# A decoder layer on one core: the opening's loads, dummy products and router fold rearranged

## The chip, the cores and the metric

The kernel runs on 1 core of one Trainium2 chip. The metric is the device time of one execution in microseconds (us); the number to forecast is the median of such runs. The engines of the core are TensorE (PE in the profile; its weight loads are PEld), VectorE (DVE), ScalarE (ACT), GpSimd (POOL) and SyncE (SP), which here only issues transfers.

## The reference, cut to what matters

```python
def reference(x, ctx_1024, mask_BxS2_bk0, L0_attn_Wq, ..., L0_ffn_b2):
    x = x + _L0_attn_ref(_layernorm(x, axis=-1), L0_attn_Wq, L0_attn_Wk, L0_attn_Wv)
    x = x + _L0_xattn_ref(_layernorm(x, axis=-1), ctx_1024, mask_BxS2_bk0, ...)
    x = x + _L0_ffn_ref(_layernorm(x, axis=-1), L0_ffn_w_red, L0_ffn_wg, ...)
    return x
```

x is 32 x 112 x 256, float32: 32 sequences of 112 tokens. The self attention has 16 heads of 16 columns and no mask. The cross attention attends from 4 query heads of 64 columns to a context of 375 rows with one key and value head; it normalises both sides with an RMS norm whose scale the kernel folds into the weights, turns queries and keys by rotary tables, and masks the context rows. The last part is a router with 8 experts:

```python
    red = x @ w_red
    wg_n = wg / jnp.maximum(jnp.linalg.norm(wg, axis=1, keepdims=True), 0.0001)
    logits = red @ wg_n.T
    gates = jax.nn.softmax(logits, axis=1)
    idx = jnp.argmax(gates, axis=1)
```

and the expert's two products with a GELU between them. Since logits are x times (w_red times wg_n transposed), the kernel multiplies the two small matrices once: that product, 256 x 8, is called the router's fold here (`wlog`).

## The kernel before, in words

One program per engine, written out by hand; the engines meet in named semaphores. Each engine's instructions run in the order in which they stand.

The first stage is a software pipeline over the 32 sequences. `iteration(i)` of each engine works on up to six sequences at once: N = i + 2 (normalise and transpose x), S = i + 1 (queries, keys, values, scores and exponentials of the self attention), C = i (products of probabilities and values, keys and values of the context, cross queries), L = i - 1 (the cross attention proper), R = i - 2 (router logits) and Q = i - 3 (places in the experts' lists). In the text "pass i" is `iteration(i)`; the opening is all that lies before pass 1: the setup, pass -1 (S and N alone) and pass 0 (no L, R, Q). The second stage, from about 640 us, runs 35 tiles of 128 tokens through their experts, after a few products of the identity with itself (L737).

The steps of the opening, with the lines of the profile:

- SyncE issues the loads (L301 to L308), in this order: ident (for transposes), misc (small tables, among them the mask that spreads the queries over heads), wqk, wv, x of sequence 0, the rotary tables, wxq, wkv, wo, wred, token, the RMS scale, wg, b1; then the context rows of sequence 0, x of sequence 1, the transposed context of sequence 0 (`context_rows`, `tokens`, `context`). The context rows and x of the next sequences follow as their buffers come free. Then come three stores that fill the experts' lists and two spare row blocks in memory (L345 to L347), from tiles that VectorE has prepared (`empty_ready`).
- VectorE fills constants (L1173 to L1182, `ones_ready`), waits for the first four loads, takes the statistics of sequence 0 (`stats1`, L967 and L970), GpSimd computes one over the standard deviation (`rstd1`, L1318 and L1320), VectorE applies both (`apply1`, L974).
- TensorE turns the normalised rows (`x_turn`, helper line L409), ScalarE copies them out of PSUM (helper line L762), TensorE multiplies them by wqk (`qk`, L453).
- ScalarE copies the keys out, VectorE spreads the queries over heads (`q_expand`, L1007), TensorE computes a rough bf16 score (`self_max`, L482) of which VectorE takes the row maxima (`self_max`, L1033), GpSimd puts them on diagonals (`diag`, L1347). TensorE computes the float32 scores (`self_scores`, L513) and subtracts the maxima (`self_shift`, L519), ScalarE takes the exponential (`self_exp`, L823). TensorE computes the values (`v`, L460) and ScalarE copies them out.
- Between pass -1 and pass 0 VectorE folds the RMS scale into wxq and wkv (L1188 to L1191), divides wg by its norms (L1193 to L1199, with GpSimd at L1392 and L1394), TensorE turns wred and wg (L677, L678), VectorE copies them (L1202, L1203), and prepares `tri`, `base` and the fill tiles (L1204 to L1208). TensorE waits for the copies (`setup_dve`).
- Pass 0 begins on TensorE with `self_pv` (probabilities times values, L560). After it TensorE multiplies the fold (L683), VectorE copies it (L1213), and TensorE waits for this copy before pass 1, whose first products are a cross maximum (`cross_max`, L500).

Of the kernel before, what the change touches and what calls it, by code (L numbers as in the profile page):

```python
# [74 lines left out]
def decoder(nc, a, out):  # L75
    with ExitStack() as ctx:
# [190 lines left out]
        def s(name):  # L267
            if name not in S_:
# [4 lines left out]
                 "ones_ready", "weights_ready", "setup_dve", "setup_pe", "setup_pool", "setup_act",  # L273
# [25 lines left out]
        def _(sp):  # L299
            for dst, name in ((ident[:], "ident"), (misc[:], "misc"), (wqk, "wqk"), (wv, "wv")):  # L300
                sp.dma_start(dst, a[name]).then_inc(Z["ld_const"], 16)  # L301
            sp.dma_start(x[:, 0, :], a["x"][0]).then_inc(Z["ld_x"], 16)
            for dst, name in ((ropeq, "ropeq"), (ropek, "ropek"), (wxq, "wxq"), (wkv, "wkv"),
                              (wo, "wo"), (wred, "wred"), (token[:], "token")):
                sp.dma_start(dst, a[name]).then_inc(Z["ld_w"], 16)
            sp.dma_start(small[:, 0:2], a["rms"]).then_inc(Z["ld_w"], 16)
            sp.dma_start(small[0:E, 16:32], a["wg"]).then_inc(Z["ld_w"], 16)
            sp.dma_start(b1[:], a["b1"]).then_inc(Z["ld_bias"], 16)  # L308

# [12 lines left out]
            def tokens(b):  # L322
                sp.wait_ge(Z["ld_x"], 16 * b)
                sp.dma_start(x[:, b, :], a["x"][b]).then_inc(Z["ld_x"], 16)


# [12 lines left out]
            context_rows(0)  # L339
            tokens(1)  # L340
            context(0)
# [64 lines left out]
        def _(pe):  # L406
# [209 lines left out]
            pe.wait_ge(Z["ld_const"], 16 * 4)  # L616
            pe.wait_ge(Z["ones_ready"], 1)
            def iteration(i, N_on=True, S_on=True, C_on=True, L_on=True, R_on=True, Q_on=True):
# [55 lines left out]
            iteration(-1, C_on=False, L_on=False, R_on=False, Q_on=False)  # L674
            pe.wait_ge(Z["weights_ready"], 1)
            for c in range(KC):
                turn(wredT_ps[:, c, :], wred[:, c, :], P, HD)  # L677
            turn(wgT_ps, small[0:E, 32:48], E, HD).then_inc(Z["setup_pe"], 1)  # L678
            pe.wait_ge(Z["setup_dve"], 1)
            iteration(0, L_on=False, R_on=False, Q_on=False)  # L680
            pe.wait_ge(Z["act_kxT"], 1)
# [77 lines left out]
        def _(act):  # L759
# [141 lines left out]
            act.wait_ge(Z["ones_ready"], 1)  # L901
            x_copy(0)
# [60 lines left out]
        def _(dve):  # L963
# [219 lines left out]
            dve.wait_ge(Z["ld_const"], 16 * 4)  # L1183
            stats1(0)
            apply1(0)
            iteration(-1, C_on=False, L_on=False, R_on=False, Q_on=False)
# [314 lines left out]
```

## Time and profile before

| | |
|---|---|
| median of 3 runs | 921.11 us (920.72 to 921.13) |
| the profiled execution's own time | 920.49 us |
| its span | 918.7 us |
| busy: PE, PEld, DVE, ACT, POOL | 860.9, 715.2, 531.0, 456.9, 348.2 us |
| TensorE's granted clock over the span | 0.975 of full speed |

The span is the time from the first to the last recorded instruction; the execution's own time has about 1.8 us more around it. Busy time counts instructions that do work, not waits, branches or transfers being issued. A line can be a helper's: all transposes carry L409, all plain copies of ScalarE L762. Float32 products are recorded as two passes each, so qk's eight products appear as sixteen.

### The profile page before, as it was taken

To read this page: it belongs to the slowest core of one execution; us is meant where nothing else is said; L and a number is where in the kernel's file an instruction comes from. 1 tells how busy PE (TensorE), PEld (TensorE's weight loads), DVE (VectorE), ACT (ScalarE), POOL (GpSimd) and SP (SyncE) were. 2 spreads that over 40 slices of the span, in tenths; PEclk is the share of its full clock that TensorE was granted. 3 is DMA by queue.
4 is the path that set the end of the run, shared out by engine and by line. 5 is a ranking of instruction groups with operands and counts; after the bars stand their busy time and mean duration, and the time that the engine had idled before them with its cause. 6 is when DMAs were issued, how large, how long until landed. Compare 5 with 4: busy or idle time off the path is not lost.

```text
span 918.7 us, 25433 instructions
## 1 busy us (share of the span) xinstructions
PE 860.9 (94%) x7413; PEld 715.2 (78%) x7414; DVE 531.0 (58%) x1596; ACT 456.9 (50%) x1317; POOL 348.2 (38%) x495
## 2 busy tenths in 40 slices
PE   3799999999999999999999999974999999999993
PEld 2477778777877787778777877753899999999993
DVE  3567777877887787778777877744122222222221
ACT  1446555655565555555555555531354454454451
POOL 2333433443344334433443344321234434334431
PEclk9999999999999999999999999985999999999998
DMA  5223333343333333422222224331211111111110
GB/s 150 84 73 90 92 97 81 88 93 94 81 88 96 91 81 88 101 63 58 66 67 52 58 66 95 139 136 28 87 52 49 54 53 53 53 47 47 52 53 9
DMA packets 37915, 69.13 MB, mean 75 GB/s; under 512 B 11442, under 2 KB 23201, under 8 KB 37506
## 3 DMA queue, kind: packets, MB, share of 16 engines
q1 hardware_dynamic: 31826, 55.93, 23.0%
q0 software_dynamic: 6064, 12.89, 4.7%
q8 instruction: 13, 0.21, 0.1%
q14 instruction: 12, 0.10, 0.0%
HBM read 57.25 MB, written 12.46 MB: 76 GB/s over the span
## 4 chain that ended last, share of the span: by engine, by line
PE 91%; DVE 3%; issue 2%; ACT 1%; DMA 1%; POOL 1%; ACTq 0%; SPq 0%; DVEq 0%; POOLq 0%
PE pair L719 14%; PE bank L729 13%; PE bank L577 9%; PE bank L409 7%; PE bank L453 6%; PE pair L513 6%; PE pair L530 5%; PE bank L418 4%; PE bank L590 3%; PE pair L519 3%; PE bank L560 3%; PE pair L534 3%; PE bank L460 3%; PE bank L466 3%; PE pair L482 2%
## 5 line engine op out<-in xcount | busy, mean ns | idle before, releaser
L762 ACT ACTIVATE arena<-bank 128x224 f32<-128x224 f32 (+2 forms) x323 | 122.5, 390 | 142.8 <-PE bank L453 46.9
L719 PEld LDWEIGHTS pair<-arena 128*128 128x128 f32 x1120 | 130.4, 192 | 3.5 <-ACT arena L762 1.8
L719 PE MATMUL pair<-arena 128*128 128x128 f32 x1120 | 130.9, 276 | 1.3 <-ACT arena L762 1.3
L729 PE MATMUL bank<-mem,arena 128*128 x560 | 126.8, 380 | 1.5 <-ACT arena L941 1.5
L729 PEld LDWEIGHTS bank<-mem,arena 128*128 128x128 f32 x560 | 103.8, 190 | 14.4 <-issue 1.9
L941 ACT ACTIVATE arena<-pair,arena 128x128 f32<-128x128 f32 x280 | 76.0, 382 | 59.6 <-PE bank L729 57.9
L1318 POOL TENSOR_SCALAR arena<-arena 112x1 f32<-112x1 f32 x96 | 19.9, 207 | 221.0 <-DVE arena L970 218.4
L409 PE MATMUL bank<-ident,arena 112*128 112x112 f32 (+2 forms) x546 | 86.1, 272 | 14.5 <-DVE arena L974 10.8
L836 ACT ACTIVATE probx<-pair,arena 125x448 f32<-125x448 f32 x96 | 57.3, 631 | 74.3 <-PE pair L534 74.3
L1257 DVE COPY arena<-mem 128x1024 f32 x35 | 24.3, 694 | 114.4 <-PE pair L719 113.4
L823 ACT ACTIVATE mem<-pair 112x896 f32<-112x896 f32 x64 | 58.6, 917 | 55.3 <-PE pair L519 55.3
L577 PE MATMUL bank<-arena,probx 125*112 125x65 f32 x768 | 84.5, 268 | 0.8 <-ACT probx L836 0.8
L409 PEld LDWEIGHTS bank<-ident,arena 112*128 112x128 f32 (+2 forms) x546 | 64.3, 144 | 25.5 <-issue 16.0
L577 PEld LDWEIGHTS bank<-arena,probx 125*112 125x112 f32 x768 | 80.0, 182 | 3.2 <-ACT probx L836 1.4
L1347 POOL TENSOR_SCALAR_AFFINE_SELECT mem<-arena 112x896 bf16<-112x896 f32 x64 | 64.5, 1008 | 44.1 <-DVE arena L1033 24.5
L1417 POOL DMA_INDIRECT arena<-x_rows,index x35 | 33.7, 962 | 109.8 <-DVE index_r L1271 93.6
L762 ACT ACTIVATE arena<-mem 128x1024 f32 x35 | 37.0, 1057 | 75.5 <-PE pair L719 70.2
L1320 POOL TENSOR_TENSOR arena<-arena,neghalf 112x1 f32<-112x1 f32 x96 | 69.0, 719 | 8.0
L453 PE MATMUL bank<-arena,mem 128*128 128x112 f32 x512 | 66.4, 284 | 1.8 <-ACT arena L762 1.8
L1033 DVE TENSOR_REDUCE arena<-pair 112x8 f32<-112x896 f32 x64 | 66.9, 1088 | 0.5 <-PE pair L482 0.5
L453 PEld LDWEIGHTS bank<-arena,mem 128*128 128x128 f32 x512 | 61.4, 196 | 2.6 <-ACT arena L762 2.1
L513 PE MATMUL pair<-mem,arena 64*112 64x448 f32 x256 | 59.5, 586 | 3.7 <-DVE arena L1033 3.7
(141 smaller groups left out, 1514.8 us busy)
## 6 DMA issues: line engine op xcount, KB each, us to landing
arena<-in_ctx SPq DMA_DIRECT2D x32, 375.0 KB
ctxT<-in_ctxT SPq DMA_DIRECT2D x32, 375.0 KB, 3.1
mem<-in_w SPq DMA_DIRECT2D x20, 512.0 KB, 8.1
mem<-in_w SPq DMA_DIRECT2D x2, 3072.0 KB, 14.0
mem<-in_x SPq DMA_DIRECT2D x32, 112.0 KB, 7.3
x_rows<-arena SPq DMA_DIRECT2D x32, 112.0 KB, 1.9
x_rows<-mem SPq DMA_DIRECT2D x32, 112.0 KB, 1.9
arena<-in_b SPq DMA_DIRECT2D x1, 1024.0 KB, 5.4
```

Of the source, the lines that this page charges most:

```text
L409: return pe.transpose(dst, src, ident[0:rows, 0:rows])
L453: mm = pe.matmul(qk_ps[:, o, :], wqk[:, c, P * o:P * o + P], xnT[:, c, :], start=(c == 0), stop=(c == KC - 1))
L513: pe.matmul(V[c][0:T, n, 0:HQ * T], kT[rows, c, :], qexp[c][rows, :, :], start=True, stop=False)
L577: mm = pe.matmul(pvx_ps[:, g, :], probx[:, t, at:at + T], vx[:, t, :], start=(t == 0), stop=(t == KT - 1))
L719: mm = pe.matmul(hT_ps[odd][:, k, :], w1_now[:, c, P * k:P * k + P], xsT[:, c, :], start=(c == 0), stop=(c == KC - 1))
L729: mm = pe.matmul(y_ps, hidT[:, k, :], w2[:, e, FC + k, :], start=(k == 0), stop=(k == FC - 1))
L762: return act.activation(dst, src, ACT.Copy)
L823: act.activation(prob[:, HC * c:HC * c + HC, :].rearrange("p (a h) t -> p a (h t)", a=2), V[c][0:T, :, 0:4 * T], ACT.Exp, scale=HD ** -0.5 ...
L941: g = act.activation(hidT[:, k, :], hT_ps[odd][:, k, :], ACT.Gelu, bias=b1_now[:, k:k + 1])
L1033: dve.tensor_reduce(nm[:, HC * c:HC * c + HC].rearrange("p (a h) -> p a h", a=2), V[c][0:T, :, 0:4 * T].rearrange("p a (h t) -> p a h t", ...
L1320: pool.tensor_tensor(rs[:, n, 1:2], rs[:, n, 0:1], neghalf[0:T, 0:1], ALU.pow).then_inc(Z[r], 1)
L1347: pool.affine_select(neg_diag[:, HC * c:HC * c + HC, :], nm[:, HC * c:HC * c + HC].unsqueeze(2).to_broadcast([T, HC, T]), [[0, HC], [1, T] ...
```

## The change

The order of SyncE's loads is new: x of sequence 0 first, then ident, wqk, misc, token, wv, the RMS scale, wkv, wxq, then the context rows of sequence 0, x of sequence 1 and the transposed context; the rotary tables, wo, wred, wg and b1 come after these. The loads have several semaphores now, so that each engine waits for what it uses.

TensorE multiplies the tile of ones with itself into an unused PSUM region (`spin`): 28 times before its first transpose, 6 times before qk(0), 24 times after it, 36 times between the rough and the float32 scores. Nothing reads these products. ScalarE computes one small exponential as its first work. VectorE makes the fill tiles between its first statistics and the first `apply1`, for which it waits for the token table. `apply1(1)` and the fold of the RMS scale stand ahead of wg's squares; the rest of wg's norm, the turning of wred and wg and the copies are moved behind pass 0. GpSimd computes `rstd1(1)` ahead of the diagonals.

```diff
         @block.sync
-            for dst, name in ((ident[:], "ident"), (misc[:], "misc"), (wqk, "wqk"), (wv, "wv")):
-                sp.dma_start(dst, a[name]).then_inc(Z["ld_const"], 16)
-            sp.dma_start(x[:, 0, :], a["x"][0]).then_inc(Z["ld_x"], 16)
-            for dst, name in ((ropeq, "ropeq"), (ropek, "ropek"), (wxq, "wxq"), (wkv, "wkv"),
-                              (wo, "wo"), (wred, "wred"), (token[:], "token")):
-                sp.dma_start(dst, a[name]).then_inc(Z["ld_w"], 16)
...
+            sp.dma_start(x[:, 0, :], a["x"][0]).then_inc(Z["ld_x"], 16)
+            sp.dma_start(ident[:], a["ident"]).then_inc(Z["ld_const"], 16)
+            sp.dma_start(wqk, a["wqk"]).then_inc(Z["ld_qkv"], 16)
+            sp.dma_start(misc[:], a["misc"]).then_inc(Z["ld_misc"], 16)
+            sp.dma_start(token[:], a["token"]).then_inc(Z["ld_token"], 16)
+            sp.dma_start(wv, a["wv"]).then_inc(Z["ld_qkv"], 16)
+            sp.dma_start(small[:, 0:2], a["rms"]).then_inc(Z["ld_w"], 16)
+            for dst, name in ((wkv, "wkv"), (wxq, "wxq")):
+                sp.dma_start(dst, a[name]).then_inc(Z["ld_w"], 16)
+            context_rows(0)
+            tokens(1)
+            context(0)
+            for dst, name in ((ropeq, "ropeq"), (ropek, "ropek"), (wo, "wo"), (wred, "wred")):
+                sp.dma_start(dst, a[name]).then_inc(Z["ld_rest"], 16)
+            sp.dma_start(small[0:E, 16:32], a["wg"]).then_inc(Z["ld_rest"], 16)
+            sp.dma_start(b1[:], a["b1"]).then_inc(Z["ld_bias"], 16)
...
         @block.tensor
-            pe.wait_ge(Z["ld_const"], 16 * 4)
+            def spin(n):
+                for _ in range(n):
+                    pe.matmul(b7[:, 0:P], ones[:, :], ones[:, :], start=True, stop=True)
+
             pe.wait_ge(Z["ones_ready"], 1)
+            spin(28)
+            pe.wait_ge(Z["ld_const"], 16)
...
             x_turn(0)
-            iteration(-1, C_on=False, L_on=False, R_on=False, Q_on=False)
+            pe.wait_ge(Z["ld_qkv"], 32)
+            spin(6)
+            qk(0)
+            spin(24)
+            self_max(0, 0)
+            self_max(0, 1)
+            spin(36)
+            self_scores(0)
+            self_shift(0, 0)
+            self_shift(0, 1)
+            v(0)
+            x_turn(1)
             pe.wait_ge(Z["weights_ready"], 1)
+            iteration(0, L_on=False, R_on=False, Q_on=False)
+            pe.wait_ge(Z["act_kxT"], 1)
+            pe.wait_ge(Z["wg_ready"], 1)
             for c in range(KC):
                 turn(wredT_ps[:, c, :], wred[:, c, :], P, HD)
             turn(wgT_ps, small[0:E, 32:48], E, HD).then_inc(Z["setup_pe"], 1)
-            pe.wait_ge(Z["setup_dve"], 1)
-            iteration(0, L_on=False, R_on=False, Q_on=False)
-            pe.wait_ge(Z["act_kxT"], 1)
+            pe.wait_ge(Z["setup_dve"], 3)
...
         @block.scalar
             act.wait_ge(Z["ones_ready"], 1)
+            act.activation(small[0:1, 12:14], ones_f[0:1, 0:2], ACT.Exp)
             x_copy(0)
...
         @block.vector
-            dve.wait_ge(Z["ld_const"], 16 * 4)
             stats1(0)
+            dve.wait_ge(Z["ld_token"], 16)
+            dve.memset(zeros, 0.0)
+            dve.memset(empty[:, :, 1:2], 0.0)
+            dve.tensor_copy(empty[:, :, 0:1].bitcast(I32), token[:, B:B + 1].unsqueeze(1).to_broadcast([P, PER, 1]))\
+               .then_inc(Z["empty_ready"], 1)
             apply1(0)
-            iteration(-1, C_on=False, L_on=False, R_on=False, Q_on=False)
-            dve.wait_ge(Z["ld_w"], 16 * 9)
+            dve.wait_ge(Z["ld_misc"], 16)
+            q_expand(0, 0)
+            q_expand(0, 1)
+            stats1(1)
+            self_max(0, 0)
+            self_max(0, 1)
+            dve.wait_ge(Z["ld_w"], 16 * 3)
             link(dve.tensor_scalar(small[:, 2:4], small[:, 0:2], 1.0, None, ALU.add))
             for c in range(KC):
                 dve.tensor_scalar(wxq[:, c, :], wxq[:, c, :], small[:, 2 + c:3 + c], None, ALU.mult)
-                dve.tensor_scalar(wkv[:, c, :], wkv[:, c, :], small[:, 2 + c:3 + c], None, ALU.mult)
-
+                k = dve.tensor_scalar(wkv[:, c, :], wkv[:, c, :], small[:, 2 + c:3 + c], None, ALU.mult)
+            k.then_inc(Z["weights_ready"], 1)
+            apply1(1)
+            dve.wait_ge(Z["ld_rest"], 16 * 5)
             link(dve.tensor_tensor(small[0:E, 48:64], small[0:E, 16:32], small[0:E, 16:32], ALU.mult))
             link(dve.tensor_reduce(small[0:E, 5:6], small[0:E, 48:64], AX.X, ALU.add))
             dve.tensor_copy(small[0:E, 6:7], small[0:E, 5:6]).then_inc(Z["setup_norm"], 1)
+            dve.tensor_copy(tri[:], misc[0:T, 124:124 + T]).then_inc(Z["setup_dve"], 1)
+            dve.tensor_copy(base[:], misc[0:T, 44:52]).then_inc(Z["setup_dve"], 1)
+            iteration(0, L_on=False, R_on=False, Q_on=False)
             dve.wait_ge(Z["setup_pool"], 1)
...
-            dve.memset(zeros, 0.0)
-            dve.memset(empty[:, :, 1:2], 0.0)
...
-            iteration(0, L_on=False, R_on=False, Q_on=False)
             dve.wait_ge(Z["wlog_pe"], 1)
...
         @block.gpsimd
             rstd1(0)
-            iteration(-1, C_on=False, L_on=False, Q_on=False)
+            rstd1(1)
+            diag(0)
+            rstd_ctx(0)
             pool.wait_ge(Z["setup_norm"], 1)
```

## Rows read from the trace of the kernel before

**Rows 1.** The page, chain that ended last: shares by engine.

```profile
PE 91%; DVE 3%; issue 2%; ACT 1%; DMA 1%; POOL 1%; ACTq 0%; SPq 0%; DVEq 0%; POOLq 0%
```

**Rows 2.** Stretch of one pass: length, busy us (instructions) of PE, PEld, DVE, ACT, POOL.

```profile
118.40:136.70 18.30, 18.27 (x178) 14.30 (x180) 14.18 (x42) 10.23 (x29) 7.64 (x12) 1.00 0.35 88
```

**Rows 3.** Chain of waits, 0 to 62 us: start, us, what.

```profile
25.59 0.50 PE bank L409 x3
...
26.65 0.97 PE bank L560 x32
...
45.64 0.38 PE pair L500 x2
```

**Rows 4.** In order of time, 0 to 30 us: start, us, engine, line, operation.

```profile
1.70 0.42 SPq L301 DMA_DIRECT2D mem<-in_wqk  x1
...
2.64 0.43 SPq L302 DMA_DIRECT2D mem<-in_x  x1
...
6.90 0.43 DVE L967 BATCH_NORM_STATS2 arena<-mem 112x6 f32<-112x256 f32 x1 [4.59 <-DMA mem<-in_x]
...
8.74 0.41 DVE L974 TENSOR_SCALAR arena<-mem,arena 112x256 f32<-112x256 f32 x1 [1.12 <-POOL arena L1320]
...
10.09 1.28 ACT L762 ACT_TABLE_LOAD   x1 [9.96 <-PE bank L409]
...
11.80 3.75 PE L453 MATMUL bank<-arena,mem 128*128 128x112 f32 x16 [1.78 <-ACT arena L762]
...
19.82 3.33 PE L513 MATMUL pair<-mem,arena 64*112 64x448 f32 x8 [1.92 <-DVE arena L1033]
...
25.31 0.63 ACT L762 ACTIVATE arena<-bank 112x256 f32<-112x256 f32 x2
...
26.80 0.27 DVE L1206 MEMSET mem<- 128x256 f32 x1
...
27.25 0.21 DVE L1208 COPY mem<-token 128x233 int32<-128x233 int32 x1
```

**Rows 5.** DMA issues, 0.5 to 2.9 and 7.9 to 8.9 us: KB, us to landing.

```profile
mem<-in_wqk SPq DMA_DIRECT2D x1, 512.0 KB, 3.9
...
misc<-in_misc SPq DMA_DIRECT2D x1, 118.0 KB, 2.5
mem<-in_x SPq DMA_DIRECT2D x1, 112.0 KB, 4.2
...
mem<-in_x SPq DMA_DIRECT2D x1, 112.0 KB, 7.0
```

**Rows 6.** In order of time, 27 to 60 us (columns of rows 4).

```profile
27.56 2.04 PE L453 MATMUL bank<-arena,mem 128*128 128x112 f32 x16
...
32.75 0.42 PE L482 MATMUL pair<-arena,mem 64*112 64x112 bf16 x8 [1.41 <-DVE mem L1007]
...
36.70 3.33 PE L513 MATMUL pair<-mem,arena 64*112 64x448 f32 x8 [1.81 <-DVE arena L1033]
...
42.69 0.41 DVE L974 TENSOR_SCALAR arena<-mem,arena 112x256 f32<-112x256 f32 x1
...
50.37 0.60 PE L534 MATMUL pair<-neg_diagx,ones 112*125 112x224 bf16 x4
...
52.79 0.41 PE L534 MATMUL pair<-neg_diagx,ones 112*125 112x224 bf16 x2
...
56.95 1.76 PE L513 MATMUL pair<-mem,arena 64*112 64x448 f32 x8
```

**Rows 7.** Columns of rows 2; behind POOL the granted clock, DMA share, GB/s.

```profile
14.00:16.00 2.00, 1.55 (x8) 1.28 (x7) 0.02 (x1) 0.41 (x2) 0.00 (x0) 1.00 0.18 71
...
38.00:40.00 2.00, 2.00 (x7) 0.36 (x3) 0.50 (x1) 0.00 (x0) 1.83 (x4) 0.50 0.30 106
...
647.50:648.00 0.50, 0.50 (x6) 0.46 (x4) 0.00 (x0) 0.00 (x0) 0.00 (x0) 0.84 0.78 180
```

**Rows 8.** In order of time, 642 us: the fill products before the second stage.

```profile
642.71 5.28 PE L737 MATMUL pair<-ident 128*128 128x128 f32 x24 [8.15 <-DMA arena<-sorted_m]
```

More of the change, by code:

```diff
@@ L272, in decoder @@
         names = ["ld_const", "ld_w", "ld_x", "ld_ctxn", "ld_ctxT", "ld_mask", "ld_early", "ld_late",
-                 "ones_ready", "weights_ready", "setup_dve", "setup_pe", "setup_pool", "setup_act",
+                 "ones_ready", "weights_ready", "ld_qkv", "ld_misc", "ld_token", "ld_rest", "wg_ready", "setup_dve", "setup_pe", "setup_pool", "setup_act",
                  "pe_xT", "pe_x2T", "pe_qk", "pe_v", "pe_q", "pe_smax", "pe_qT", "pe_xmax", "pe_sexp", "pe_x3T",
@@ L299, in _ @@
         def _(sp):
-            for dst, name in ((ident[:], "ident"), (misc[:], "misc"), (wqk, "wqk"), (wv, "wv")):
-                sp.dma_start(dst, a[name]).then_inc(Z["ld_const"], 16)
-            sp.dma_start(x[:, 0, :], a["x"][0]).then_inc(Z["ld_x"], 16)
-            for dst, name in ((ropeq, "ropeq"), (ropek, "ropek"), (wxq, "wxq"), (wkv, "wkv"),
-                              (wo, "wo"), (wred, "wred"), (token[:], "token")):
-                sp.dma_start(dst, a[name]).then_inc(Z["ld_w"], 16)
-            sp.dma_start(small[:, 0:2], a["rms"]).then_inc(Z["ld_w"], 16)
-            sp.dma_start(small[0:E, 16:32], a["wg"]).then_inc(Z["ld_w"], 16)
-            sp.dma_start(b1[:], a["b1"]).then_inc(Z["ld_bias"], 16)
             def context(b):
@@ L337, in weights @@
                 sp.dma_start(mem[:, at], a["w"][:, at]).then_inc(Z["ld_early"], 16)
-            context_rows(0)
-            tokens(1)
-            context(0)
             context_rows(1)
@@ L1199, in _ @@
             dve.tensor_scalar(small[0:E, 32:48], small[0:E, 16:32], small[0:E, 9:10], None, ALU.mult)\
-               .then_inc(Z["weights_ready"], 1)
+               .then_inc(Z["wg_ready"], 1)
             dve.wait_ge(Z["setup_pe"], 1)
@@ L1203, in _ @@
             dve.tensor_copy(wgT[:], wgT_ps).then_inc(Z["setup_dve"], 1)
-            dve.tensor_copy(tri[:], misc[0:T, 124:124 + T]).then_inc(Z["setup_dve"], 1)
-            dve.tensor_copy(base[:], misc[0:T, 44:52]).then_inc(Z["setup_dve"], 1)
-            dve.memset(zeros, 0.0)
-            dve.memset(empty[:, :, 1:2], 0.0)
-            dve.tensor_copy(empty[:, :, 0:1].bitcast(I32), token[:, B:B + 1].unsqueeze(1).to_broadcast([P, PER, 1]))\
-               .then_inc(Z["empty_ready"], 1)
-            iteration(0, L_on=False, R_on=False, Q_on=False)
             dve.wait_ge(Z["wlog_pe"], 1)
```

## The prediction

> **What bounds the kernel now.** I read the page first, for its chain of waits: TensorE carries 91% of the span [rows 1]. The busy time by stretch then shows one full pass of the main loop at 18.27 us of products in 18.30 us [rows 2]. From pass 1 on nothing but TensorE counts, and what happens earlier can only move the start of that train. So the question is one number: when does TensorE issue the first product of pass 1? In the chain it is L500 at 45.64 us [rows 3]. All that the change touches lies before it, and I assume that everything behind it moves by as much as it does.
>
> I then read the first 57 us in order of time [rows 4, 6], with the DMA issues [rows 5] and the granted clock [rows 7], and cut the opening at three points: the start of qk(0), TensorE's first block of products (11.80 us); its end (15.55, 11.80 + 3.75); and the start of the first P·V products of pass 0 (L560, 26.65 us) [rows 3, 4].
>
> **To the start of qk(0).** Now VectorE's statistics wait for x's rows, fifth DMA on SyncE's queue, until 6.90; the normalisation runs at 8.74, and qk starts 3.06 us after that, 1.28 of which is ScalarE's table load [rows 4].
>
> x goes first. The second DMA of the queue, misc, about as large as x's rows, landed 2.5 us after its issue [rows 5]; x, issued first, some 0.9 us ahead of where wqk stands now (1.70 [rows 4]), lands by about 0.8 + 2.5 = 3.3 us, and the normalisation could follow 1.84 us later (6.90 to 8.74 now), at 5.1. But apply1(0) is queued on VectorE behind a new wait for the token table. Its DMA is the fifth issue, at about 2.64 us, behind x, ident, wqk and misc (112 + 64 + 512 + 118 KB). In the trace wqk lands at 1.70 + 3.9 = 5.60 with 694 KB up to its end and x at 2.64 + 4.2 = 6.84 with 1,062 KB [rows 4, 5]; the token's end is at 823 KB, by proportion 6.0 us. These two landings are also its bounds. Two fills and a copy follow it, 0.66 us (26.80 to 27.46) [rows 4]. So apply1(0) starts near 6.7, not 5.1: the token is what is late next. **Gain 2.0 us**, bounds 1.2 to 2.5.
>
> The early exponential moves the table load under that wait, where ScalarE idles: **gain 1.3**.
>
> Six dummy products stand between x's transposes and qk(0), while ScalarE copies for 0.4 us. At the lower clock they may overrun it: **loss 0.1**, bounds 0 to 0.4. wv now lands behind the token; a further 256 KB at the same pace (1.24 us for 368 KB) is 0.9 us, so 6.9, before the 8.5 at which qk(0) is due.
>
> **The clock.** The same sixteen passes of qk take 3.75 us at 11.80 and 2.04 us at 27.56 [rows 4, 6]; the scores block L513 takes 3.33 us at 19.82 and at 36.70, and 1.76 us at 56.95 [rows 4, 6]. Under the block at 36.70 the granted clock is shown, 0.50 of full speed at 38 to 40 us, the 1.2 GHz level [rows 7]. For 14 to 16 us the column reads 1.00 [rows 7], against these durations. I trust the durations, and take TensorE to be at 1.2 GHz from its first product until about 23 us; by the column the opening would already run at the upper level, the dummies could win nothing, and the sum would be the third case below, 918.5, instead of 916.1. The Trainium skill's page "TensorE: Matmul & The Clock Gate" (Part 1) says that the lower level is the default and that activity releases it. By that rule the opening starts at 1.2 GHz and the sum is 916.1; the durations agree with it, the column does not.
>
> What raised the clock: unbroken products from 19.82 to about 23.1, from 36.70 to 40.03 [rows 4, 6], and 24 unbroken fill products from 642.71, with the clock up just before 648, 5 us later [rows 7, 8]. What did not: the 3.75 us of qk(0) alone, since the scores behind it were still slow [rows 4]. In these three places the clock was up 3.3 to 5 us after the products had begun; I carry that over as it stands. The first 28 dummies (from about 2.4 us) last some 3 to 4 us and then TensorE idles until 7.4; I don't count on them. From x's transposes at 7.4 on the queue of dummies leaves no gap, so the rise falls between 10.7 and 12.4, inside or at the end of qk(0) (8.55 to 12.3 at the lower level). qk(0) thus saves between 0 and 1.7 (if the first burst did it); **I take 0.8**. The first scores block then runs wholly at the upper level: **gain 1.57** (3.33 - 1.76).
>
> **The price of the dummies.** In TensorE's order 24 + 36 dummies and self_max's two groups (2 x 0.42 [rows 6]) lie between the end of qk(0) and the scores, which now start 4.27 us after it (15.55 to 19.82), held by VectorE's maxima. They are hidden while 60 p + 0.84 is under 4.27, p under 0.057 us. No row shows a 128-column bf16 product by itself. From L534 (224 columns), two more products cost 0.19 us (0.60 - 0.41), 0.095 each or 0.054 for 128 columns [rows 6]; that is the lower bound. The upper one is L737's 0.22 (5.28 / 24) [rows 8], float32 at the lower clock. I take 0.065, close to the bf16 row: 60 x 0.065 + 0.84 = 4.74, **loss 0.4** (0 to 1.4 if p is 0.08).
>
> **From the scores to pass 0.** Now the values copy ends near 25.69 (half of L762's pair at 25.31) and self_pv could go at 25.75, but it waits for the router's fold until 26.65 [rows 3, 4]. With that gone: **gain 0.9**. Other jobs keep their cover: VectorE's folding of wxq and wkv and apply1(1) run under the scores; x's second rows, if they again take 7.0 us from an issue near 5.4, land at 12.4, before stats1(1) needs them at about 13.5; ctxT, issued 0.5 us behind them, has until kv(0) at about 23 [rows 5]. The small weights at the queue's end, issued by 9.2, come by about 16.2 if they take as long; VectorE asks for them near 17 and has no path work until pass 0's output at about 24. The fills sent to memory leave SyncE earlier, with nothing queued behind them that could go sooner.
>
> **The fold's new place.** Behind pass 0 TensorE turns three tiles (25.59), VectorE copies them, and TensorE goes on (26.65): 1.06 us in a row [rows 3]. There it stands between the last product of pass 0 and L683, on the chain. VectorE's normalisation ahead of it, three instructions on 8 rows, is covered: VectorE is through pass 0 at 43.1 (42.69 + 0.41 [rows 6]), 2.5 us ahead of L500, of which TensorE's fold and its copy take about 0.8. **Loss 1.06**, bounds 0.6 (the copies partly given back by pass 1) and 1.2. So the fold's move is a wash.
>
> **Sum.** 2.0 + 1.3 - 0.1 + 0.8 + 1.57 - 0.4 + 0.9 - 1.06 = 5.0 us. The profiled execution took 920.49 us, so 915.5; the median of the runs shown is 0.6 above it, so I forecast 916.1. The scores of pass 0 (36.70 at 0.50) I leave as slow as they are: the gap before them stays.
>
> **Rivals.**
> *Both clocks (914.4).* The first 28 dummies raise the clock for good (0.9 more), or the shifted pass 0 keeps it through its scores (1.57 more): 915.2 or 914.5, both 913.6. For it: a burst of 3 to 4 us ahead of qk(0) is near what raised it at 19.82. Against: the idle time after it, and the products in pass 0 stay as sparse as at 32 to 36 us.
> *The clock was not it (918.5).* The column is right, qk(0) is slow for another reason, and the dummies only cost: 2.0 + 1.3 - 0.1 - 0.4 + 0.9 - 1.06 = 2.6 gained. For it: the 1.00 at 14 to 16 us. Against: the factor of 1.8 to 1.9 is the same as at 36.70, where 0.50 is shown.
> *The dummies stand in the way (slower).* If a dummy costs L737's 0.22 us, the scores start 60 x 0.22 + 0.84 - 4.27 = 9.8 us late, against 5.4 gained elsewhere: 4.4 slower, 925.5. It decides from p = 0.147 on. Should the clock stay low throughout, p near 0.13 makes 4.4 late, both clock terms go, and it ends 1.3 slower at 922.4. For it: nothing else on the path is as long as 60 serial instructions. Against: every bf16 row is below 0.09 per 128 columns.
>
> **How the numbers follow.** The forecast case (915.2 to 917.2 by itself) gets 0.52, both clocks 0.20, the clock was not it 0.15, the dummies in the way 0.09 (0.05 of it within the bound below, 0.04 slower); 0.04 is left for a token later than bounded, halved between small gains and losses. About 0.2%, 1.84 us, is what a measurement of this kernel can tell from no change. So: faster 0.89, same 0.06, slower 0.05. The range has to reach both neighbours of the forecast case: 913.4 to 918.8.
>
> **What the changed profile would show.** L974 first at 6.7 us, behind the copy of the token; no table load between x's transposes and their copy; qk(0) starting near 8.5 and taking between 2.0 and 3.7 us; the first L513 block at 1.76 us, starting 4.3 to 4.8 us after qk(0)'s end; the first L560 block near 20.6; 1.1 us more between the last cross-maximum product of pass 0 and L683; L500 of pass 1 at 40.6 instead of 45.64; passes of 18.3 us as before. The prediction is wrong if that L500 comes at the same time as now, if the dummies run over 0.1 us each, or if a later stage does not move with the opening.

## The result and the profile after

The changed kernel takes 916.55 us (median of 6 runs, 915.92 to 918.70), the kernel before in the same rounds 921.12 us (6 runs, 920.55 to 922.55). The ratio is 0.9953, 95% interval [0.994, 0.9966]: 4.6 us faster. The profiled executions are 920.49 us before and 917.78 us after, so the profile of after shows one of its slower executions, 1.2 us above its median, and 2.7 us is what its lines have to add up to.

The opening of the changed kernel in order of time, the lines that answer to [rows 4] and [rows 6] (start and duration in us, engine, line, operation, tiles, count, and in brackets the idle time ahead with what ended it):

```profile
0.78 1.28 ACT L922 ACT_TABLE_LOAD   x1 [0.65 <-PEq L1519]
2.38 3.17 PE L621 MATMUL bank<-ones 128*128 128x128 bf16 x28 [2.38 <-DVE arena L1203]
5.82 0.27 DVE L1206 MEMSET mem<- 128x256 f32 x1 [2.15 <-DMA token<-in_token]
6.39 0.40 DVE L995 TENSOR_SCALAR arena<-mem,arena 112x256 f32<-112x256 f32 x1
7.72 2.04 PE L456 MATMUL bank<-arena,mem 128*128 128x112 f32 x16
9.60 1.50 PE L621 MATMUL bank<-ones 128*128 128x128 bf16 x24
11.89 2.18 PE L621 MATMUL bank<-ones 128*128 128x128 bf16 x36
13.41 0.43 DVE L988 BATCH_NORM_STATS2 arena<-mem 112x6 f32<-112x256 f32 x1 [2.01 <-DMA mem<-in_x]
14.04 2.09 DVE L1054 TENSOR_REDUCE arena<-pair 112x8 f32<-112x896 f32 x2
16.19 1.76 PE L516 MATMUL pair<-mem,arena 64*112 64x448 f32 x8 [2.11 <-DVE arena L1054]
30.64 3.33 PE L516 MATMUL pair<-mem,arena 64*112 64x448 f32 x8 [2.22 <-DVE arena L1054]
34.69 1.85 PE L469 MATMUL bank<-wxq,arena 128*112 128x256 f32 x4
40.91 0.61 PE L703 MATMUL bank<-arena 16*128 16x8 f32 x4 [0.58 <-DVE arena L1238]
41.79 0.38 PE L503 MATMUL pair<-arena 64*112 64x375 bf16 x2 [0.27 <-DVE arena L1240]
```

Lines have moved: `apply1` is L995 (was L974), `stats1` L988 (L967), qk L456 (L453), the scores L516 (L513), `self_pv` L563 (L560), `cross_max` L503 (L500), the maxima L1054 (L1033), the dummies L621. The normalisation starts at 6.39 right behind the token's fills, qk(0) at 7.72 and at the upper clock (2.04 us). But the scores start only at 16.19, 6.43 us after qk(0)'s end. TensorE was through with the 36 dummies at 14.07; it waited for VectorE's maxima, and these stood behind `stats1(1)`, which waited for x of sequence 1 until 13.41.

The chain of waits of the same execution, to be read against [rows 3] (start, length, what the time went to):

```profile
5.45 7.86 DMA mem<-in_x
13.41 0.44 DVE arena L988
...
15.05 1.09 DVE arena L1054
16.19 1.76 PE pair L516 x8
...
19.90 0.70 issue
20.60 0.97 PE bank L563 x32
...
30.64 3.33 PE pair L516 x8
...
39.92 0.43 PE bank L412 x3
40.37 0.41 DVE arena L1237
40.91 0.62 PE bank L703 x4
...
41.79 0.38 PE pair L503 x2
42.33 0.90 PE bank L563 x32
43.23 3.59 PE bank L456 x16
```

A transfer of 7.86 us heads the chain; before, the fold on VectorE stood ahead of L560. Between 39.92 and 41.79 lies the moved fold: turns, VectorE's copies, products, one more copy. And behind it qk of pass 1, at 43.23, takes 3.59 us, where the same chain has 1.97 for this block in pass 0.

The busy time by stretch says why (stretch; its length, then busy time of PE, PEld, DVE, ACT and POOL with instructions; granted clock, DMA share, GB/s):

```profile
8.00:10.00 2.00, 2.00 (x24) 2.00 (x24) 0.00 (x0) 0.20 (x1) 0.00 (x0) 1.00 0.90 219
30.00:32.00 2.00, 1.36 (x4) 0.77 (x6) 1.97 (x5) 0.00 (x0) 2.00 (x1) 0.50 0.59 164
34.00:36.00 2.00, 2.00 (x6) 1.43 (x7) 0.00 (x0) 0.92 (x1) 1.26 (x3) 0.50 0.02 6
44.00:45.00 1.00, 1.00 (x7) 1.00 (x6) 0.00 (x0) 0.00 (x0) 0.13 (x1) 0.50 0.00 0
```

The granted clock is 0.50, the 1.2 GHz level, under the scores of pass 0 (30 to 32 us), still under the cross queries (34 to 36), where L469 takes 1.85 us, and again in pass 1 (44 to 45). In before's trace it is 1.00 throughout this part of pass 1 (44 to 49 us there).

Both profiled executions, cut at five marks (us; the last column is what each piece gained):

| mark | before | after | gained in the piece |
|---|---|---|---|
| qk(0) starts | 11.80 | 7.72 | 4.08 |
| qk(0) ends | 15.55 | 9.76 | 1.71 |
| first `self_pv` of pass 0 | 26.65 | 20.60 | 0.26 |
| first product of pass 1 | 45.64 | 41.79 | -2.20 |
| P·V block of the cross attention in pass 5 | 127.41 | 125.26 | -1.70 |
| second stage, first block of products | 648.67 | 645.95 | +0.57 |
| span | 918.7 | 916.0 | -0.02 |

The opening up to pass 0 gained 6.05 us; passes 0 and 1 gave nearly all of 3.9 us back in this execution (of the last 1.70, 1.6 are lost by the scores of pass 1, at 54.72 against 56.95).

### The profile page after: what moved, and what is told of

It reads as the page before. It is cut to its first block, busy times and chain, and to the rows that moved or that the text cites. A ratio compares the mean times of both kernels' runs of the same rounds, so it can differ in the third digit from the quotient of the medians.

```text
span 916.0 us, 25621 instructions
## 1 busy us (share of the span) xinstructions
PE 866.4 (95%) x7507; PEld 719.4 (79%) x7508; DVE 532.8 (58%) x1596; ACT 457.9 (50%) x1318; POOL 356.1 (39%) x495
## 4 chain that ended last, share of the span: by engine, by line
PE 92%; DVE 3%; DMA 1%; issue 1%; ACT 1%; SPq 1%; POOL 0%; ACTq 0%; DVEq 0%; POOLq 0%
PE pair L739 14%; PE bank L749 13%; PE bank L580 9%; PE bank L456 7%; PE bank L412 7%; PE pair L516 6%; PE pair L533 5%; PE bank L421 4%; PE pair L522 3%; PE bank L593 3%; PE bank L563 3%; PE bank L463 3%; PE bank L469 3%; PE pair L537 3%; PE pair L485 2%; PE pair L503 2%
## 5 line engine op out<-in xcount | busy, mean ns | idle before, releaser
L1345 POOL TENSOR_SCALAR arena<-arena 112x1 f32<-112x1 f32 x96 | 34.3, 357 | 217.5 <-DVE arena L991 215.0
L412 PE MATMUL bank<-ident,arena 112*128 112x112 f32 (+3 forms) x546 | 85.7, 271 | 5.6 <-issue 1.3
L412 PEld LDWEIGHTS bank<-ident,arena 112*128 112x128 f32 (+3 forms) x546 | 64.4, 144 | 17.4 <-issue 7.9
L1054 DVE TENSOR_REDUCE arena<-pair 112x8 f32<-112x896 f32 x64 | 66.9, 1088 | 0.9 <-PE pair L485 0.9
L1347 POOL TENSOR_TENSOR arena<-arena,neghalf 112x1 f32<-112x1 f32 x96 | 63.8, 665 | 8.0
L456 PE MATMUL bank<-arena,mem 128*128 128x112 f32 x512 | 66.3, 284 | 0.1
L516 PE MATMUL pair<-mem,arena 64*112 64x448 f32 x256 | 57.9, 572 | 4.3 <-DVE arena L1054 4.3
L456 PEld LDWEIGHTS bank<-arena,mem 128*128 128x128 f32 x512 | 61.3, 196 | 0.8 <-issue 0.5
```

Of the source, the lines that this page charges most:

```text
L412: return pe.transpose(dst, src, ident[0:rows, 0:rows])
L456: mm = pe.matmul(qk_ps[:, o, :], wqk[:, c, P * o:P * o + P], xnT[:, c, :], start=(c == 0), stop=(c == KC - 1))
L516: pe.matmul(V[c][0:T, n, 0:HQ * T], kT[rows, c, :], qexp[c][rows, :, :], start=True, stop=False)
L1054: dve.tensor_reduce(nm[:, HC * c:HC * c + HC].rearrange("p (a h) -> p a h", a=2), V[c][0:T, :, 0:4 * T].rearrange("p a (h t) -> p a h t", ...
L1347: pool.tensor_tensor(rs[:, n, 1:2], rs[:, n, 0:1], neghalf[0:T, 0:1], ALU.pow).then_inc(Z[r], 1)
```

## The experiments

All were timed in five rounds, each kernel beside the kernel before on its own chip. Times are medians in us; "pass 1" and "pass 5" are the marks of the table above in the profiled execution, whose time comes last.

| kernel | median (runs, range) | ratio to before, 95% interval | pass 1 | pass 5 | profiled |
|---|---|---|---|---|---|
| after | 916.55 (6, 915.92-918.70) | 0.9953 [0.994, 0.9966] | 41.79 | 125.26 | 917.78 |
| x1_early | 916.48 (6, 914.46-918.04) | 0.9947 [0.9933, 0.9961] | 41.46 | 124.91 | 916.61 |
| token_late | 916.20 (6, 915.60-918.63) | 0.9953 [0.994, 0.9966] | 40.53 | 123.99 | 915.60 |
| x1_token | 915.56 (6, 913.72-917.38) | 0.9934 [0.992, 0.9948] | 40.99 | 122.85 | 915.55 |
| no_dummies | 921.59 (12, 918.21-923.37) | 0.9996 [0.9983, 1.0008] | 43.61 | 126.98 | 922.24 |
| fold_old | 915.67 (5, 915.02-917.74) | 0.9939 [0.9926, 0.9952] | 42.31 | 124.17 | 916.22 |
| pass0_dummies | 915.84 (6, 914.20-918.24) | 0.9943 [0.9929, 0.9958] | 39.57 | 121.34 | 915.41 |
| no_first28 | 916.88 (5, 915.25-918.20) | 0.9945 [0.9933, 0.9958] | 41.93 | 125.28 | 917.97 |
| dummies_only | 923.39 (11, 920.14-925.45) | 1.0014 [1.0002, 1.0025] | 48.46 | 130.31 | 922.75 |
| loads_only | 919.45 (12, 917.86-921.84) | 0.9975 [0.9963, 0.9987] | 44.43 | 126.20 | 918.92 |
| combined | 908.70 (4, 907.97-909.69) | 0.9864 [0.985, 0.9879] | 32.71 | 114.43 | 907.97 |
| combined_cold | 910.86 (4, 909.09-911.91) | 0.9873 [0.9855, 0.9891] | 34.56 | 116.25 | 911.91 |

An interval is 1.1 to 1.7 us wide to either side, and the executions of one kernel lie 2 to 5 us apart, so a difference of a microsecond between two rows decides nothing by itself.

### The new wait for x of sequence 1, and the token

```diff
 # x1_early
             sp.dma_start(wv, a["wv"]).then_inc(Z["ld_qkv"], 16)
+            tokens(1)
...
             context_rows(0)
-            tokens(1)
             context(0)
```

> The changed kernel with one DMA moved: the rows of x of sequence 1 are issued right behind wv instead of behind the context rows. Theory (the second rows of x set the end of the opening): stats1(1) no longer waits (it starts near 11.4 us instead of 13.41), the first float32 scores start near 14.1 instead of 16.19, held then by the 36 dummies, the first P.V block near 18.5 instead of 20.60, and the time falls by 2.1 us to about 914.5. Rival (the dummies or VectorE's maxima hold the scores anyway): the scores stay at 16.2 and the time at 916.5.

Measured: 916.48, no difference. The wait is gone, and x landed 4.2 us after its issue instead of 7.86 (it now also stands ahead of the RMS scale, wkv and wxq). In order of time, the kernel with x of sequence 1 early:

```profile
8.75 3.36 PE L456 MATMUL bank<-arena,mem 128*128 128x112 f32 x16
...
13.66 0.42 DVE L988 BATCH_NORM_STATS2 arena<-mem 112x6 f32<-112x256 f32 x1
...
16.43 1.76 PE L516 MATMUL pair<-mem,arena 64*112 64x448 f32 x8
```

The statistics wait for nothing, but the scores come at 16.43, no earlier than in after. The token came later here (the normalisation starts at 7.20), and behind the same 28 dummies qk(0) ran 3.36 us. So my theory that this wait alone cost the median two microseconds fell: with qk(0) as slow as this, VectorE's maxima end at 16.38 without it, and the 36 dummies at 16.42.

```diff
 # token_late (x1_token: this and the edit above)
             stats1(0)
-            dve.wait_ge(Z["ld_token"], 16)
-            dve.memset(zeros, 0.0)
-            ...
             apply1(0)
+            dve.wait_ge(Z["ld_token"], 16)
+            dve.memset(zeros, 0.0)
+            ...
```

> The changed kernel with the wait for the token table and the three fills moved behind apply1(0). Theory (the second rows of x set the end): apply1(0) comes near 4.8 us instead of 6.39 and qk(0) near 6.6 instead of 7.72, and yet the scores stay at 16.2 because stats1(1) still waits for x until 13.3: no change, 916.5. Rival (the token sets the end, as the prediction had it): the whole opening comes 1.1 to 1.6 us earlier, 915.2.

> Both moves together: rows of x of sequence 1 behind wv, token wait and fills behind apply1(0). Theory: with the second rows of x out of the way the token's wait counts too: qk(0) near 6.6 us, scores near 13.0, first P.V block near 17.4, time 913.4, 3.1 below the changed kernel. Rival (each wait is hidden by the other engine's work): no more than the first move alone, 914.5 or 916.5.

Measured: 916.20 for the token alone, no change; 915.56 for both, 1.0 us better in the median, inside the intervals and not the 913.4 expected. The normalisation comes at 4.86 and 4.73 us, but TensorE then waits for wv. The line of the kernel with both edits:

```profile
7.38 0.82 PE L621 MATMUL bank<-ones 128*128 128x128 bf16 x6 [1.46 <-DMA mem<-in_wv]
```

The six dummies behind the wait start at 7.38 and qk(0) at 7.99, for 3.70 us. In the kernel with the token alone moved it starts at 7.36, for 3.42 us; in after at 7.72. The token was covering the wait for wv (1.46 us here, 0.77 with the token alone moved): with one late arrival removed the next one takes its place.

### What the dummies are worth

```diff
 # no_dummies (no_first28: the first line alone)
-            spin(28)
-            spin(6)
-            spin(24)
-            spin(36)
```

> The changed kernel without any of its 94 dummy products. Theory (the dummies raise the clock, but half of what that gives is lost in the wait for the second rows of x): qk(0) takes 3.75 us again (7.3 to 11.1), which costs nothing since the scores wait for x until 16.2 anyway; the scores block takes 3.3 us instead of 1.76, and the time rises by about 1.6 us to 918.1. Rival (the clock was not it): qk(0) keeps 2.04 and the scores 1.76, time 916.5 or lower. Second rival (the full forecast worth of the clock, 2.4 and more): 919 or above.

> The changed kernel without its first 28 dummies; the other 66 stay. Theory of the prediction (the first burst is not counted on): the clock rises within qk(0) in either case, time 916.5 to 917. Rival (the first burst raised the clock before qk(0), as the 2.04 us of qk(0) in the changed kernel's profile say): qk(0) takes 3.0 to 3.75 us, the scores start 0 to 1.5 us later, 917 to 918.

Measured: without any dummies 921.59, as slow as before; by the ratios the 94 products are worth 4.0 us, by the medians 5.0, the second rival's time. The kernel without them:

```profile
8.33 3.73 PE L456 MATMUL bank<-arena,mem 128*128 128x112 f32 x16 [0.49 <-issue]
...
16.86 3.33 PE L516 MATMUL pair<-mem,arena 64*112 64x448 f32 x8 [2.40 <-DVE arena L1050]
...
654.73 5.47 PE L735 MATMUL pair<-arena 128*128 128x128 f32 x32 [1.85 <-ACT arena L778]
```

qk(0) and the scores are back at the lower level, and the first `self_pv` of pass 0 is at 23.01 instead of 20.60: 2.4 us, and that is the part of the dummies' worth that the opening shows. At pass 5 the difference is 1.7, at the start of the second stage 2.9, at the end 4.5. The last piece is the second block of the second stage, 5.47 us where after has 3.84 for the same 32 products. Of the twelve executions four took 918.2 to 919.2 us and eight 920.6 to 923.4, and the profiled one is of the eight; so I read some 2 us of the median as a clock that falls once more, behind the start of the second stage, in most executions of this kernel. The trace shows the fall (granted clock 0.50 at 656 to 658 us, 1.00 there in after), and the mean granted clock on record parts the executions in the same way: 0.973 in each of the four, 0.967 in each of the eight. The four by themselves, 918.4 in the median, are 1.9 us above after, close to the 1.7 at pass 5. So about 2 us of the dummies' worth lie in the opening and the first passes; whether the rest has to do with the dummies at all is open (loads_only, also without them, is at 0.967 in two of twelve). The third case ahead of the result, that the clock had nothing to do with it, falls here. Without only the first 28, the time is 916.88 and qk(0) takes 3.75 us, yet the first `self_pv` comes at 20.68, against 20.60: what the first burst saves in qk(0), the wait for x takes away. Here the scores follow the 36 dummies without a gap (both near 16.3), as in x1_early and x1_token; the maxima had ended 0.05 to 0.13 us before, so the dummies held the path by no more than that.

### The fold's place

```diff
 # fold_old
             pe.wait_ge(Z["weights_ready"], 1)
+            pe.wait_ge(Z["wg_ready"], 1)
+            (turns of wred and wg)
+            pe.wait_ge(Z["setup_dve"], 1)
             iteration(0, L_on=False, R_on=False, Q_on=False)
             pe.wait_ge(Z["act_kxT"], 1)
-            pe.wait_ge(Z["wg_ready"], 1)
-            (turns of wred and wg)
             pe.wait_ge(Z["setup_dve"], 3)
```

VectorE's part, the rest of the norm and the copies, goes ahead of its `iteration(0)` as well. The kernel loads_only is the same with all dummies removed, so that each of the two has a twin that differs in the fold's place alone.

> The changed kernel with the router's norm and fold back in front of pass 0, all else as changed. Theory A (the move is a wash, as forecast): the first P.V block comes 0.9 us later, the 1.9 us between the last cross maximum of pass 0 and pass 1 shrink by about 1.0, time 916.5. Theory B (the gap in TensorE's work at the fold's new place also lets the clock fall in pass 1, as the changed kernel's profile shows at 43 to 46.5 us): pass 1 runs at the upper clock throughout, and the time falls by up to 1.6 us, to about 915.0.

> The changed kernel without dummies and with the fold back in front of pass 0: the new order of loads, the early table load and the new order on VectorE and GpSimd alone. Theory: qk(0) starts near 8.3 us and takes 3.75, the maxima wait for the second rows of x until 14.1, the scores start at 16.9 and take 3.3, the first P.V block comes near 24, 2.7 us earlier than in the kernel before, and pass 1 keeps the upper clock: 918.4. Rival (what was left without dummies, 921.6, came from the loads and not from the fold's place): 921.

Measured: 915.67 against after's 916.55; without dummies 919.45 against 921.59. By the ratios the old place is 1.3 and 1.9 us better; in both pairs the intervals overlap, but the sign is the same. (The second pair's profiled executions are 3.3 us apart. Of that 0.8 lies ahead of pass 5 and 1.8 between there and the second stage's first block, 1.2 of it in the products of the identity, 5.46 us against 4.26; these are at the lower level for longer, so this pair says little about the fold.) For the first pair the traces say where. The kernel with the fold in its old place reaches `self_pv` of pass 0 later (22.20), and pass 1 at 42.31, half a microsecond behind after; then:

```profile
42.31 0.38 PE L503 MATMUL pair<-arena 64*112 64x375 bf16 x2 [0.27 <-DVE arena L1241]
...
42.78 0.97 PE L563 MATMUL bank<-mem,arena 112*32 112x112 f32 x32
43.69 2.04 PE L456 MATMUL bank<-arena,mem 128*128 128x112 f32 x16
```

qk of pass 1 runs at 2.04 us, where the same view has 3.66 in after, and the P·V block of pass 5 is 1.1 us ahead of after's. In the profiled executions the lower clock of pass 1 appears in after, x1_early, token_late, no_dummies and no_first28, which all have TensorE's pauses for the moved fold there (0.58 and 0.27 us) behind a pass 0 whose scores ran at the lower level. It does not appear in before, dummies_only, fold_old and loads_only, where the turns and their pause stand earlier. Of the kernels with the late fold, x1_token and pass0_dummies, whose lower clock in pass 0 is shorter (by 0.07 us in the scores) or absent, do not show it either. So the new place costs its 1.06 us and, in five of the seven profiled executions that have it, 1.6 more; in none of the six others, combined and combined_cold among them. That the pauses are the cause is argued from this count, one execution to a kernel; the medians alone would not carry it.

### Dummies without the loads

```diff
 # dummies_only: the kernel before, its order of loads, table load and fold kept
+            spin(28)
             x_turn(0)
+            spin(6)
             qk(0)
+            spin(24)
             self_max(0, 0), self_max(0, 1)
+            spin(36)
             self_scores(0)
```

> The kernel before with the 94 dummies alone, at the places of the change; loads, table and fold as before. Theory (the parts are worth their gain only together): the scores block falls to 1.76 us and qk(0) to between 2.0 and 3.75, but the fold before pass 0 hangs on GpSimd's diagonals and VectorE's normalisation, which start from VectorE's maxima and not from the scores, so only what qk(0) saves reaches pass 0: 0 to 1.7 gained, 919.4 to 921. Rival (the sum of the forecast, term by term): 0.8 + 1.57 - 0.4 = 2.0 gained, 919.1.

Measured: 923.39, ratio 1.0014 [1.0002, 1.0025], slightly slower than before, which neither case had. The kernel with the dummies alone:

```profile
17.83 2.09 DVE L1048 TENSOR_REDUCE arena<-pair 112x8 f32<-112x896 f32 x2 [0.24 <-PE pair L482]
...
20.04 1.76 PE L513 MATMUL pair<-mem,arena 64*112 64x448 f32 x8
...
25.74 0.38 PE L409 MATMUL bank<-ident,arena 128*16 128x128 f32 x2 [1.98 <-DVE small L1214]
...
26.80 1.61 PE L560 MATMUL bank<-mem,arena 112*32 112x112 f32 x32 [0.58 <-DVE arena L1218]
28.34 3.00 PE L453 MATMUL bank<-arena,mem 128*128 128x112 f32 x16
```

The scores do run at the upper level and end earlier. qk(0) does not (3.75 us from 11.64), and the scores begin 4.65 us after its end, 0.38 more than in before: VectorE's maxima wait for the rough scores behind the 24 dummies, and the 36 dummies end last. But `self_pv` cannot go before the fold, whose turns wait for VectorE's norm until 25.74; it starts at 26.80, where before had 26.65 [rows 3]. TensorE has idled for 1.98 us, and then runs L560 and qk at the lower level, 3.00 us for what took 2.04 [rows 6]. The gain in the scores went into a wait, and behind the wait the clock was lower. Loads with the early table load and the new order on VectorE and GpSimd (loads_only) gain 2.3 us by the ratio, dummies alone lose 1.3; both together with the fold at its old place (fold_old) gain 5.6, and the whole change 4.3. The parts do not add.

### The scores of pass 0, and a better kernel

```diff
 # pass0_dummies: in iteration(0), into PSUM regions that are free there
+                spin(18, V[0])
                 self_max(S, 0)
+                spin(7, V[1])
                 x2_turn(C), self_max(S, 1)
+                spin(32)
                 self_scores(S)
```

> The changed kernel with 57 more dummies in pass 0, where TensorE waits (18 ahead of the rough scores, 7 between their halves, 32 behind them), into PSUM banks that nobody reads there. Theory (the lower clock in pass 0 costs 1.57 us in the scores and about 0.8 in what follows): the second scores block takes 1.76 us instead of 3.33, the granted clock stays 1.00 from 28 to 40 us, and the time falls by about 2.4 us to 914.1. Rival (the clock only falls at another place instead): no change, 916.5.

Measured: 915.84, 0.7 us better than after in the median, less than expected and inside the intervals. The kernel with dummies in pass 0:

```profile
31.18 1.76 PE L516 MATMUL pair<-mem,arena 64*112 64x448 f32 x8 [0.33 <-DVE arena L1061]
...
40.94 2.04 PE L456 MATMUL bank<-arena,mem 128*128 128x112 f32 x16
...
648.00 0.44 PE L733 MATMUL bank<-ident,arena 128*128 128x128 f32 x2 [1.71 <-DMA arena<-x_rows,index]
```

The scores of pass 0 and qk of pass 1 are at the upper level, and the P·V block of pass 5 comes 3.9 us earlier than in after. The span is only 2.5 us shorter: 0.4 is gone by the start of the second stage, 1.0 within it. Of that 0.9 goes in the first two tiles of the second stage, where TensorE waits 1.71 us for the gathered rows (0.40 in after); why these come no sooner stays open.

The kernel combined has these dummies, x of sequence 1 and the small router weights ahead of wv, the token table last, and the fold's parts where their engines have nothing on the path: the norm on VectorE and GpSimd right behind `apply1(0)`, the turns behind qk(0), `stats1(1)` behind the maxima, the products behind `x_turn(1)`. It starts with 24 dummies instead of 28, and wv has a semaphore of its own, so that qk(0) no longer waits for it.

```diff
 # combined, TensorE
             qk(0)
-            spin(24)
+            (turns of wred and wg), spin(8)
             self_max(0, 0), self_max(0, 1)
-            spin(36)
+            spin(27)
             self_scores(0), self_shift(0, 0), self_shift(0, 1), v(0), x_turn(1)
+            (products of the fold)
             iteration(0, ...)
-            (turns, products and copy of the fold)
 # combined, SyncE: x0, ident, wqk, misc, wg, wred, x1, wv, rms, wkv, wxq, context, ..., token
```

> All together: second rows of x and wv ahead, wv with a semaphore of its own, token and fills late, the norm and the fold wholly inside the opening's idle time, statistics of sequence 1 behind the maxima, dummies also in pass 0. Theory: qk(0) near 6.5 us, first scores near 12.4, first P.V block near 16.8, no lower clock in pass 0 and nothing between pass 0 and pass 1: pass 1 starts near 34 us instead of 41.8, time 908 to 911. Rival (the clock or the context's rows take it back): 913 or above.

> The combined version without its dummies in pass 0. Theory: the clock falls in pass 0 again, the scores there take 3.3 us and q_proj up to 1.9, and the time is 1.6 to 2.4 us above the combined version's 908.7, 910.3 to 911.1. Rival (the clock is given back elsewhere, as the small gain of the pass 0 dummies by themselves, 0.7, suggests): 909.4 or less.

Measured: 908.70, ratio 0.9864, 7.9 us below after; 910.86 with the dummies of pass 0 left out, which makes them worth 2.2 us by the medians and 0.8 by the ratios, inside the intervals. In the profiled pair pass 1 begins 1.85 us later without them; the scores of pass 0 take 2.82 us. That execution of combined_cold also has a block of the second stage at 5.46 us, as in no_dummies, so the medians overstate them. The kernel combined:

```profile
6.32 2.04 PE L457 MATMUL bank<-arena,mem 128*128 128x112 f32 x16
...
12.21 1.76 PE L517 MATMUL pair<-mem,arena 64*112 64x448 f32 x8
...
15.86 0.61 PE L711 MATMUL bank<-arena 16*128 16x8 f32 x4
16.70 0.97 PE L564 MATMUL bank<-mem,arena 112*32 112x112 f32 x32 [0.24 <-issue]
...
26.35 1.76 PE L517 MATMUL pair<-mem,arena 64*112 64x448 f32 x8
```

qk(0), both score blocks and `self_pv` are at the upper level, the scores follow qk(0)'s end by 3.85 us instead of 6.43, and the fold's products stand where TensorE idled for 0.70 us ahead of `self_pv` in after's chain. Pass 1 begins at 32.71. Each of x1_early, token_late, fold_old and pass0_dummies alone moved the median by less than 1 us; combined has these and more, and moved it by 7.9. I read this as each edit no longer uncovering the next late arrival; which of its parts carry the gain was not tested one by one.

## Why the prediction came out as it did, step by step

The forecast of 916.1 lies 0.45 us below the median, and part of that is luck. In the profiled execution two terms were 0.9 us too small each, the start of qk(0) and its own length, and the wait for x's second rows took 1.8 more than was booked there; these errors cancel, so that by its terms the sum to the first `self_pv` was 6.07 us, and the trace has 6.05. Behind that point two more terms were off.

- *To the start of qk(0): 3.2 forecast, 4.08 measured.* The token was what came late, as forecast, but landed 3.0 us after its issue; the normalisation started at 6.39, not 6.7, so that term is 2.35 instead of 2.0. From there to qk(0) took 1.33 us instead of 3.06, a gain of 1.7 where the table load and the six dummies were put at 1.2. The table load stands at 0.78, where ScalarE has nothing else to do.
- *"I don't count on them."* This step on the first 28 dummies failed in the profiled execution: qk(0) took 2.04 us, 1.7 saved, not 0.8. It is not a settled size: with the same 28 dummies it took 2.04 in pass0_dummies, 3.06 in fold_old, 3.36 in x1_early, 3.42 in token_late and 3.70 in x1_token, and 3.75 without them.
- *"x's second rows ... land at 12.4, before stats1(1) needs them at about 13.5."* This step failed. They landed at 13.3, and since qk(0) had started and run sooner, VectorE was free for them at 11.4. The scores came 6.43 us after qk(0) instead of 4.27: 2.2 lost, where 0.4 was booked, for another cause. What it cost in the median is not shown: x1_early, without the wait, is no faster, and in its profiled execution, with qk(0) slow, the wait would have ended beside other work.
- *The dummies' own price.* At 0.061 to 0.0625 us each at the upper level (36 in 2.18, 24 in 1.50) the 0.065 was near. They ended at 14.07, 2.1 us before the scores, and cost nothing on the path of this execution; where nothing else held the scores, in dummies_only, they cost 0.38, the 0.4 of the forecast. At the lower level the first 28 took 0.113 each, over the 0.1 that the prediction named as a sign of being wrong, but ahead of the path.
- *The scores' clock, 1.57,* is what the trace shows, 3.33 to 1.76; no_dummies loses it.
- *"So the fold's move is a wash."* The stretch between the last cross maximum of pass 0 and pass 1 grew by 1.06 us as forecast, and 0.85 came in ahead of `self_pv`. But behind the pauses there the clock fell in pass 1 and cost another 1.6 us. The step priced the instructions of the new place and not the clock behind them; the first product of pass 1 came at 41.79, not at 40.6.
- *"The scores of pass 0 I leave as slow as they are."* They stayed at 3.33, but the lower clock reached further: L469 took 1.85 us, 1.03 in before, and pass 0 as a whole lost 1.1 more than the fold.
- *"Everything behind moves by as much as it does."* Roughly: from pass 5 to the second stage after made up 0.57 us, but pass0_dummies lost 1.4 behind pass 5, and no_dummies 1.6 in one block of the second stage.

With the last three points the profiled execution gained 2.7. In the median, 4.6, less must have been lost. The mean granted clock goes with that, 0.971 in this execution and in the one at 918.70, 0.972 or 0.973 in the four at 915.92 to 916.64; in what place it was higher, no profile of such an execution of after shows. Of the other cases, "the clock was not it" is refuted by no_dummies, where qk(0) and the scores go back to 3.73 and 3.33 us on the same loads; "the dummies stand in the way" by their 0.06 us; "both clocks" half happened, ahead of qk(0) and not in pass 0, and was cancelled by the wait for x.

## What to carry to other kernels

A load's arrival is priced by what stands ahead of it in its queue, and against the moment when the engine will ask for it after the change, not before: each step that ends sooner turns a transfer which was just hidden into the next wait. Edits on parallel chains may pay only together (here -1.3 and 2.3 us alone, 5.6 as a pair), so time the pair before a part is dropped for being worth nothing. And a step moved into a busy stream costs its own length and, where it makes the busiest engine pause behind a stretch of sparse work, sometimes the lower clock for what follows (1.6 us in five of seven executions here). Filling such places with unread products is cheap (0.06 us each here at the upper level), but pays only where the engine is the one that sets the end.

## What the runs showed of the hardware that was not expected

One program does not get the same clock in each execution: its mean was 0.973 in four executions of no_dummies and 0.967 in eight. Nor did nearly equal openings get it: qk(0) took 2.04, 3.36 and 3.42 us in three of them. And one block of the second stage took 3.84 us in most profiled executions and 5.47 or 5.46 in two. That goes with a spread of 2 to 5 us in 917, wider than most of the steps that were to be told apart.

The granted clock's column reads 1.00 from the start, under the first 28 dummies at 0.113 us as under the next 24 at 0.0625 (2.4 to 5.6 us is the stretch of the former; 8 to 10 us, shown above, holds the end of qk(0) and the first of the latter). In the opening the durations have to be read; in the stretches of pass 0 and pass 1 shown above column and durations agree.

The place in the queue decides: x of sequence 1, 112 KB, took 7.86 us behind wkv, wxq and the context rows and 4.2 us ahead of them. In the trace of before there is a stretch in which the context rows are in flight, with x of sequence 1 (landing at 14.9) and the transposed context (15.7) behind them:

```profile
11.50:15.00 3.50, 3.20 (x15) 3.20 (x16) 0.00 (x0) 0.24 (x1) 0.00 (x0) 1.00 0.32 124
```

The DMA engines are busy 0.32 of the time, at 124 GB/s, while two transfers are still to land. The Trainium skill's page "DMA: Bandwidth & Descriptors" (Why a DMA increments its semaphore by 16 and not by 1) says that a transfer is spread over the largest number of engines, sixteen at most, that divides the slowest dimension on both of its sides. For context rows in 125 partitions that would be five of sixteen, 0.31 by estimate; the row agrees, though no run here moved them alone or in another shape.
